# Two expert layers: GpSimd splits hidden rows and follows a written order

### What is the reference?

```python
# x: 8 sequences x 512 rows x 128, float32
x = x + 0.5 * ffn(layernorm(x))      # f = 0 in the kernel
x = x + attn(layernorm(x))           # 16 heads of 8, ternary weights
x = x + 0.5 * ffn(layernorm(x))      # f = 1, the same weights

def ffn(x):                          # T = 4096 rows, 8 experts, each row goes to 2
    probs = softmax(rms_norm(x) @ router_w.T)
    topk_p, topk_i = top_k(probs, 2)
    rw = topk_p / sum(topk_p)
    # each expert takes its first 640 rows, in order of row number
    xg = x[dispatch]                                  # 8 x 640 x 128
    h = silu(xg @ rg) * (xg @ ru)                     # 8 x 640 x 512
    routed = scatter_add((h @ rd) * weight_of_row)
    shared = (silu(x @ sg) * (x @ su)) @ sd           # 4096 x 1024 hidden
    return shared + routed
```

### Which lines change?

- Float32 down products stay in units 0 to 7 alone. The others of `WHOLE` (8 to 23 and 112 to 127) become split units.
- The low parts of `h` in units 8 to 36 and 120 to 127 are made by GpSimd; VectorE makes those of 37 to 119.
- The raw weights of experts 0 and 1 are loaded behind the first two stored chunks of rows. GpSimd makes their two parts a third at a time in units 10 to 15. The counting table gets a tile of its own, shortened to runs of 8.
- Behind the list, GpSimd has a written order of gathers, weight low parts and result writes, with no pacing by units: 30 gathers before the low part of expert 2, and the last ten between later experts.
- GpSimd adds the two read-back rows of each chunk (`sum_back`); VectorE adds one sum to `x` where it added two rows.
- Smaller: the down weights' high part is made at unit 4 for unit 16 (first layer), and constants used once are loaded into a reused tile.

```diff
-WHOLE = (*range(3 * SEG), *range(UNITS - 2 * SEG, UNITS))
+WHOLE = tuple(range(SEG))
 SPLIT = [n for n in range(UNITS) if n not in WHOLE]
 ROUTE = 19
 LIST = ROUTE + 17
-PACE = LIST + 3
+LOW_POOL = [n for n in SPLIT if n < LIST + 1 or n >= UNITS - SEG]
+LOW_DVE = [n for n in SPLIT if n not in LOW_POOL]
+FIRST = SEG + 2
...
-                count_b = wraw2[:].rearrange("p u j i -> p (u j i)")[:, 0:2048].bitcast(BF16).rearrange("p (c t) -> p c t", t=TILES)
+                count_w = t_("count", [P, P * RUN // 2])
+                count_b = bcast_at(count_w[:].bitcast(BF16).rearrange("p (c t) -> p c t", t=RUN), 2, TILES // RUN)
+                by_run = lambda ap: ap.rearrange("p c (g t) -> p c g t", t=RUN)
...
-                    eng.wait_ge(S["lo_made"], S0 + SPLIT.index(n) + 1)
+                    if n in LOW_POOL:
+                        eng.wait_ge(S["lo_by_pool"], f * len(LOW_POOL) + LOW_POOL.index(n) + 1)
+                    else:
+                        eng.wait_ge(S["lo_by_dve"], f * len(LOW_DVE) + LOW_DVE.index(n) + 1)
...
-                            if e < 2:
-                                sp.wait_ge(S["cols_made"], 2 * (f + 1))
-                            elif e < 4:
-                                sp.wait_ge(S["w_first"], 2 * f + e - 1)
-                            else:
+                            if 2 <= e < 4:
+                                sp.wait_ge(S["w_first"], 3 * (2 * f + e - 1))
+                            elif e >= 4:
...
+                            if c < 2:
+                                weights(c)
...
-                        for e in range(NE):
+                        for e in range(2, NE):
                             weights(e)
-                            if f == 0 and e == 1:
+                            if f == 0 and e == 3:
+                                sp.wait_ge(S["cols_made"], 2)
...
-                        def first_weights(e):
-
-                            pool.wait_ge(s_wraw[e], 48 * (f * (NE // 2) + 1))
-                            pool.tensor_copy(ws[e][0][:], wraw[e][:]).then_inc(S["w_first_high"], 1)
-                            pool.wait_ge(S["w_first_high"], 2 * f + e + 1)
-                            for i in range(3):
-                                last = pool.tensor_tensor(ws[e][1][:, i, :], wraw[e][:, i, :], ws[e][0][:, i, :], ALU.subtract)
-                            last.then_inc(S["w_first"], 1)
-
-                        def gather(j):
-                            if j == 0:
+                        def first_weights(e, i):
+
+                            if i == 0:
+                                pool.wait_ge(s_wraw[e], 48 * (f * (NE // 2) + 1))
+                            pool.tensor_copy(ws[e][0][:, i, :], wraw[e][:, i, :]).then_inc(S["w_first_high"], 1)
+                            pool.wait_ge(S["w_first_high"], 3 * (2 * f + e) + i + 1)
+                            pool.tensor_tensor(ws[e][1][:, i, :], wraw[e][:, i, :], ws[e][0][:, i, :], ALU.subtract).then_inc(S["w_first"], 1)
+
+                        def low(n):
+                            at = SPLIT.index(n)
+                            pool.wait_ge(S["h_hi"], S0 + at + 1)
+                            w, r, q = width(n), n % SPLITS, at % SPLITS
+                            pool.tensor_tensor(hs[1][:, q, 0:w], h_[:, r, 0:w], hs[0][:, q, 0:w], ALU.subtract).then_inc(S["lo_by_pool"], 1)
+
+                        def gather_rows(e):
+                            if e == 0:
                                 pool.wait_ge(S["listed"], f + 1)
                                 for c in range(CHUNKS - XR, CHUNKS):
                                     wait_stored(pool, c)
                                 pool.wait_ge(S["wd_stored"], 16 * (f + 1))
-                            pool.wait_ge(S["gu_made"], U0 + PACE + j // 2)
-                            pool.indirect_dma_start(
-                                out=xg[:, j, :], out_offset=None, in_=xn_dram,
-                                in_offset=bass.IndirectOffsetOnAxis(gidx[:, j:j + 1], 0), bounds_check=TILES * P - 1, oob_is_err=False,
-                            ).then_inc(s_xg[j // ST], 16)
-
-                        def split_low(e, part):
-
-                            pool.wait_ge(S["w_high_gu" if part == 0 else "w_high_d"], (NE - 2) * f + e - 1)
-                            rows = (0, 1) if part == 0 else (2,)
-                            for i in rows:
-                                last = pool.tensor_tensor(ws[e % 2][1][:, i, :], wraw[e % 2][:, i, :], ws[e % 2][0][:, i, :], ALU.subtract)
-                            last.then_inc(S["w_low_gu" if part == 0 else "w_low_d"], 1)
+                            for j in range(ST * e, ST * (e + 1)):
+                                pool.indirect_dma_start(
+                                    out=xg[:, j, :], out_offset=None, in_=xn_dram,
+                                    in_offset=bass.IndirectOffsetOnAxis(gidx[:, j:j + 1], 0), bounds_check=TILES * P - 1, oob_is_err=False,
+                                ).then_inc(s_xg[e], 16)
+
+                        def split_low(e):
+
+                            hi, lo, raw = ws[e % 2][0], ws[e % 2][1], wraw[e % 2]
+                            pool.wait_ge(S["w_high_gu"], (NE - 2) * f + e - 1)
+                            pool.tensor_tensor(lo[:, 0, :], raw[:, 0, :], hi[:, 0, :], ALU.subtract)
+                            pool.tensor_tensor(lo[:, 1, :], raw[:, 1, :], hi[:, 1, :], ALU.subtract).then_inc(S["w_low_gu"], 1)
+                            pool.wait_ge(S["w_high_d"], (NE - 2) * f + e - 1)
+                            pool.tensor_tensor(lo[:, 2, :], raw[:, 2, :], hi[:, 2, :], ALU.subtract).then_inc(S["w_low_d"], 1)
+
+                        def sum_back(c):
+
+                            pool.wait_ge(s_back[c], 32 * (f + 1))
+                            pool.tensor_tensor(back[c][:, 0], back[c][:, 0], back[c][:, 1], ALU.add).then_inc(S["r_summed"], 1)
...
-                        for e in range(2):
-                            first_weights(e)
-                        for j in range(NJ):
-                            gather(j)
-                        for part in range(2):
-                            split_low(2, part)
-                        for e in range(NE):
-                            if e + 3 < NE:
-                                split_low(e + 3, 0)
+                        for n in LOW_POOL[:-SEG]:
+                            low(n)
+                            if FIRST <= n < FIRST + 6:
+                                first_weights((n - FIRST) // 3, (n - FIRST) % 3)
+                        for e in range(6):
+                            gather_rows(e)
+                        split_low(2)
+                        put_rows(0)
+                        split_low(3)
+                        put_rows(1)
+                        split_low(4)
+                        gather_rows(6)
+                        split_low(5)
+                        put_rows(2)
+                        split_low(6)
+                        gather_rows(7)
+                        put_rows(3)
+                        split_low(7)
+                        for e in range(4, NE):
                             put_rows(e)
-                            if e + 3 < NE:
-                                split_low(e + 3, 1)
+                        for c in range(CHUNKS):
+                            low(UNITS - SEG + c)
+                            sum_back(c)
...
-                            if f == 0 and n == 16:
+                            if f == 0 and n == 4:
...
-                                dve.tensor_tensor(col1[:, k, :, :], count_b, bcast_at(digits[:, 0, k, :], 1, P), ALU.is_equal)\
+                                dve.tensor_tensor(by_run(col1[:, k, :, :]), count_b, by_run(bcast_at(digits[:, 0, k, :], 1, P)), ALU.is_equal)\
...
-                            dve.wait_ge(s_back[c], 32 * (f + 1))
+                            dve.wait_ge(S["r_summed"], C0 + c + 1)
                             xc = x[:, TPB * c:TPB * (c + 1), :]
                             if c < CHUNKS - 1:
                                 dve.wait_ge(S["x_added"], C0 + c + 1)
-                            mine.link(dve.tensor_tensor(xc, xc, back[c][:, 0], ALU.add))
-                            dve.tensor_tensor(xc, xc, back[c][:, 1], ALU.add).then_inc(S["r_added"], 1)
+                            dve.tensor_tensor(xc, xc, back[c][:, 0], ALU.add).then_inc(S["r_added"], 1)
...
-                            if 1 <= n <= UNITS and n - 1 in SPLIT:
+                            if 1 <= n <= UNITS and n - 1 in LOW_DVE:
...
-                                        pe.wait_ge(S["w_first"], 2 * f + e + 1)
+                                        pe.wait_ge(S["w_first"], 3 * (2 * f + e + 1))
```

More of the change, by code:

```diff
@@ L48 @@
 BEFORE = 6
+RUN = 8
 UNITS = (CHUNKS + NE) * SEG
@@ L59 @@
 LIST = ROUTE + 17
-PACE = LIST + 3
+LOW_POOL = [n for n in SPLIT if n < LIST + 1 or n >= UNITS - SEG]
```

(36 more changed lines are left out.)

### What does the profiler show before the change?

One profiled execution on the slowest core, in us unless ns is written; L12 is line 12 of the kernel. 1 busy time (PEld: TensorE's weight loads), 2 busy tenths in 40 slices (PEclk: granted clock), 3 DMA queues, 4 the chain that ended last, 5 costly groups with the idle time before them and its releaser, 6 DMA issues. The chain is left out here.

```text
span 1077.7 us, 18448 instructions
## 1 busy us (share of the span) xinstructions
PE 942.1 (87%) x6627; PEld 679.6 (63%) x6627; DVE 714.8 (66%) x1423; ACT 580.9 (54%) x959; POOL 383.7 (36%) x366
## 2 busy tenths in 40 slices
PE   3999898799953769999989999999699989959998
PEld 2667688699732445555555555554366668959985
DVE  5437686488496887787777887682243685738856
ACT  3444256477313447867666767747344433637742
POOL 2200377677312106161515341000130007767760
PEclk9999999799985789999999999999889989979999
DMA  7150222231320000000000000000113223222118
GB/s 208 40 176 5 87 75 55 68 100 39 109 72 1 1 1 1 2 1 2 3 3 2 2 2 2 2 2 2 50 40 114 71 42 99 55 61 87 59 40 237
DMA packets 79756, 54.40 MB, mean 50 GB/s; under 512 B 13360, under 2 KB 72368, under 8 KB 79408
## 3 DMA queue, kind: packets, MB, share of 16 engines
q1 hardware_dynamic: 73072, 41.25, 13.0%
q0 software_dynamic: 5120, 10.82, 3.4%
q10 hardware_dynamic: 1472, 1.12, 0.4%
HBM read 32.85 MB, written 20.19 MB: 49 GB/s over the span
## 5 line engine op out<-in xcount | busy, mean ns | idle before, releaser
L756 DVE TENSOR_TENSOR h<-ps,silu 128x512 f32<-128x512 f32 (+1 forms) x256 | 150.7, 589 | 202.5 <-ACT silu L486 199.3
L486 ACT ACTIVATE silu<-ps 128x512 f32<-128x512 f32 (+1 forms) x256 | 132.7, 518 | 279.7 <-PE ps L913 279.3
L1371 DVE TENSOR_REDUCE a_negm<-ps 128x1 bf16<-128x384 f32 (+3 forms) x352 | 217.8, 641 | 67.8 <-PE ps L1465 65.1
L1276 ACT ACTIVATE a_pm<-ps 128x1024 f32<-128x1024 f32 x160 | 164.1, 1028 | 78.1 <-PE ps L1486 76.4
L1463 PE MATMUL ps<-a_kt,a_qt 128*128 128x384 bf16 (+3 forms) x512 | 138.1, 312 | 18.0 <-DVE a_negm L1371 16.1
L1484 PE MATMUL ps<-a_qt,a_kt 128*128 128x384 bf16 (+3 forms) x512 | 116.7, 302 | 8.6 <-DMA a_qt<-a_nmt 4.7
L763 DVE TENSOR_TENSOR h_lo<-h,h_hi 128x320 fp32r<-128x320 f32 (+1 forms) x176 | 114.6, 651 | 0.0
L1463 PEld LDWEIGHTS ps<-a_kt,a_qt 128*128 128x128 bf16 x512 | 51.3, 101 | 95.3 <-DVE a_negm L1371 64.8
L913 PE MATMUL ps<-xgthi,whi 128*128 128x320 f32 x256 | 82.0, 320 | 23.9 <-POOL wlo L409 23.9
L1465 PE MATMUL ps<-mask_qk,ident_b 128*128 128x128 bf16 x512 | 100.6, 226 | 0.0
L1500 PE MATMUL ps<-a_pm,a_v 128*32 128x512 f32 (+3 forms) x1024 | 95.5, 444 | 1.1 <-ACT a_yt L1264 1.1
(11 more groups left out here) (236 smaller groups left out, 1949.2 us busy)
## 6 DMA issues: line engine op xcount, KB each, us to landing
routed_rows<-zero SPq DMA_DIRECT2D x16, 512.0 KB, 5.9
first<-routed_rows SPq DMA_DIRECT2D x20, 256.0 KB, 4.9
xn_rows<-xn SPq DMA_DIRECT2D x16, 256.0 KB, 2.4
wraw<-rg SPq DMA_DIRECT2D x16, 256.0 KB, 2.6
wraw<-ru SPq DMA_DIRECT2D x16, 256.0 KB, 3.0
wraw<-rd SPq DMA_DIRECT2D x16, 256.0 KB, 3.7
wraw<-routed_rows SPq DMA_DIRECT2D x12, 256.0 KB, 4.6
x<-x_in SPq DMA_DIRECT2D x4, 512.0 KB, 9.7
```

Of the source, the lines that this page charges most:

```text
L486: act.activation(s_[:, n % 2, 0:width(n)], ps[:, 2 * (n % 2), 0:width(n)], ACT.Silu).then_inc(S["silu_made"], 1)
L756: dve.tensor_tensor(h_[:, n % SPLITS, 0:w], ps[:, 2 * (n % 2) + 1, 0:w], s_[:, n % 2, 0:w], ALU.mult)\
L1276: act.activation(pm[j % 2][:, c, :], ps[:, bank:bank + 2, :].rearrange("p b c -> p (b c)"), ACT.Exp, scale=SC).then_inc(A["exp_made"], 1)
L1371: dve.tensor_reduce(negm[:, t, h:h + w], src, AX, ALU.max, negate=True).then_inc(A["m_reduced"], 1)
```

### How long did it take before?

| | before |
|---|---|
| time, median of 3 | 1079.19 us |
| profiled execution, its own time | 1079.55 us |
| its span in the profile | 1077.7 us |
| TensorE matmuls busy | 942.1 us (87%) |
| VectorE busy | 714.8 us (66%) |
| ScalarE busy | 580.9 us (54%) |
| GpSimd busy | 383.7 us (36%) |

### Faster or slower?

The edit cost 1.2% of the run time.

The changed kernel takes 1091.62 us (median of 4 runs, 1089.31 to 1091.99) against 1078.54 us before (4 runs): a ratio of 1.0122, 95% interval 1.0105 to 1.0139, some 13 us slower.

What follows compares the result with a forecast made beforehand. TensorE was taken to bound the expert layers, with GpSimd's late low part its longest wait. About 15.6 - 6.5 = 9 us a layer, 18 us in all, plus 2 us from relieving VectorE, gave 1059 us, range 1043 to 1074 us.

Steps and rivals of the forecast that it cites:

- in each of the last eight units a low part and a row sum: Expert layers' last eight units: GpSimd needs 2.5 us against TensorE's 2.26 us a unit, costing about 2 us a layer.
- VectorE is rid of a 0.73 us low part a unit where routing crowds it: Units where routing crowds VectorE: moving the low part of `h` to GpSimd gains 2 us more.
- The early weight parts in units 10 to 15 overfill GpSimd: Units 10 to 15: GpSimd needs about 3.0 us each, a little more than a unit lasts, costing 1 to 2 us.
- The written order covers the wait of 12 us a layer: Third expert's weights: low parts begin about 13 us earlier, removing almost all the wait and about 1 us of slow matmuls a layer.
- The write of the fourth expert's results (expert 3): Behind two late gather groups, it ends some 5 us after VectorE wants the buffer, costing TensorE 3 us a layer.
- A split down product takes 0.70 us in place of 0.86 us: Of 32 newly split units a layer, the 16 early ones save 2.6 us; the last eight's saving is eaten.
- The forecast's strongest way to a slower kernel: GpSimd's subtractions slow beside busy VectorE, delaying tail and result writes: some 15 us a layer back, about 1090 us; slower 0.12.

### Why was the prediction wrong?

The forecast was 1059 us, faster by 20 us; the kernel took 1091.62 us, slower by 13 us.

In what follows, a unit is one of the 128 steps of an expert layer, 128 hidden channels each. A low part is the subtraction that makes the second half of a split hidden row `h`, and a row sum adds the two rows that the experts wrote for one row of `x`. The front is a layer up to its first expert, the tail its last 16 units and what follows them.

**The main cause is the tail of each expert layer, where GpSimd and VectorE work side by side and hold each other up.** With the last 16 units put back as they were (float32 down products, no low parts and no row sums on GpSimd), the kernel took 1077.16 us: 14.5 us less than the changed one, which is more than the whole loss. The tails had grown by 7.8 us in the first layer and 8.5 us in the second (43.4 to 51.9 us).

- *The step that failed: in each of the last eight units a low part and a row sum are 2 x 1.24 = 2.5 us of GpSimd against 2.26 us of TensorE, so about 2 us a layer.* Two things were missed. GpSimd took 2.95 us a unit, since half of its operations rose from 1.28 to 1.7 us beside VectorE. And VectorE's operations with both operands in SBUF rose from 0.69 to as much as 1.76 us beside a GpSimd operation. The second is a cause by itself: with the low parts given back to VectorE, and so only sums on GpSimd, the kernel took 1085.68 us; with the sums given back, and so only low parts on GpSimd, 1085.75 us. In both, GpSimd has one operation a unit and pauses between most of them, and the tail is still some 5 us longer than before (in the first of the two VectorE also stood 2.4 us for rows read back late). A sum by engines kept apart could not show this. The trace before could: 30 of its 128 low parts of the experts' rows (128x320) took 0.79 to 1.23 us, each beside a GpSimd subtraction, and the others about 0.48 us. Two of them, and the GpSimd row beside the first:

```profile
1012.49 1.31 POOL L409 TENSOR_TENSOR wlo<-wraw,whi 128x512 fp32r<-128x512 f32 x1
1012.97 1.20 DVE L763 TENSOR_TENSOR h_lo<-h,h_hi 128x320 fp32r<-128x320 f32 x1
1014.49 0.47 DVE L763 TENSOR_TENSOR h_lo<-h,h_hi 128x320 fp32r<-128x320 f32 x1
```

- *"VectorE is rid of a 0.73 us low part a unit where routing crowds it", 2 us gained.* The 0.73 us is a mean with held ones in it; undisturbed, a low part takes 0.68 us. VectorE was rid of it and paid more: routing steps of 0.43 us took 1.48 us beside GpSimd's subtractions, and in the front of the second layer TensorE's gate and up matmuls came to wait 4.3 us for `h` (0.8 us before). That front grew from 146.8 to 148.8 us. With the low parts of units 8 to 36 back on VectorE it was 146.4 us, and the kernel took 1088.61 us, a difference its runs alone would not settle.
- *The early weight parts in units 10 to 15 overfill GpSimd, 1 to 2 us.* This cost did not show: TensorE waited for a low part of `h` from GpSimd in the tails alone.
- *The written order covers the wait of 12 us a layer, and 1 us of slow matmuls behind it.* The wait of TensorE for the low part of the third expert's weights did vanish. But between the first expert's start and the third's, only 8.2 us were won (36.9 to 28.7 us): GpSimd makes those three low parts back to back, a VectorE subtraction of 0.48 us was held 4.78 us beside them, and TensorE waited 2.6 us for it.
- *The write of the fourth expert's results (expert 3) ends 5 us after VectorE wants that buffer again, 3 us a layer on TensorE.* Right mechanism, nearly right waits, too small a price: VectorE stood 5.4 us for the buffer, TensorE 3.7 us, and from the third expert on 5.8 us were lost in the second layer (73.9 to 79.7 us). Behind that wait six matmuls took 1.60 us that take 0.88 us elsewhere; the mean granted clock was 0.83 from 1021 to 1038 us and 1.00 from 985 to 1000 us, so part of that stretch ran at 1.2 GHz in place of 2.4 GHz. With a third result buffer the kernel took 1083.97 us, 7.6 us less; with that buffer and the tail put back, 1068.60 us.
- *A split down product takes 0.70 us in place of 0.86 us.* Right: a unit bound by TensorE takes 2.10 us, 2.26 us before. In the last eight units it brought nothing, since TensorE did not set their pace.

So, in the second layer: 2.0 us lost in the front, 2.4 us won in the experts in place of some 10 us, 8.5 us lost in the tail, together 8.1 us. In the first: 1.9 us won up to its last sections, 7.8 us lost there. The attention layer between was 1.6 us shorter: 8.1 + 5.9 - 1.6 = 12.4 us, the difference of the two spans.

The forecast's strongest way to a slower kernel named this corner, GpSimd slow beside a busy VectorE, the tail delayed, about 1090 us, at 0.12. Its figure lies near the measured time, with half of the mechanism: what was not seen is that the hold works on VectorE too, and in the tail harder (up to 1.07 us more an operation there, 0.4 us more on GpSimd).

The rows show which operations are held: `h`, with one operand in PSUM, stays at 0.66 to 0.69 us beside any GpSimd operation; additions and subtractions of two SBUF tensors do not. Nor is one SBUF tensor always safe: a bf16 scaling of one tensor by a number per partition took 0.55 us, and 1.60 us where a low part of GpSimd started at 882.28 us.

```profile
878.56 0.55 DVE L732 TENSOR_SCALAR second<-first,cst 128x1280 bf16<-128x1280 bf16 x1
882.31 1.60 DVE L732 TENSOR_SCALAR second<-first,cst 128x1280 bf16<-128x1280 bf16 x1
```

The Trainium skill, page "SBUF — State Buffer", section "SBUF: two separate sides", states such a rule: GpSimd and VectorE share one pair of ports as an exclusive lock, taken for a whole instruction, and VectorE needs it for an operation with two SBUF inputs or in a two-port performance mode. By that rule the addition waits until the low part is through, and the trace agrees: 1.76 us where the addition alone takes 0.69 us.

### What carries over to other kernels?

Work moved from VectorE to GpSimd to relieve VectorE must be priced on both: here one GpSimd subtraction of 1.28 us added up to about 1.07 us to a VectorE operation of two SBUF tensors that met it, more than the 0.68 us that was moved. Before moving, look in the timeline at what the engine left behind does at that moment, and from where it reads, and look in the trace before for operations of one shape that take two different times. And where a reordering brings work forward, follow the buffers of what it puts back: here gathers and low parts went ahead of the write of one expert's results. Of the 8.2 us won 5.8 us were lost again, and a third result buffer, in memory that nothing else used at that time, regained 4.6 us.

### What was not expected of the hardware?

- VectorE's held subtraction of 4.78 us began, by the profile, before the three GpSimd operations beside it (950.39 against 951.09 us) and ended behind the third (955.17 against 954.81 us): it was not let in between them. Beside two such operations the same subtraction took 2.63 us (975.66 us). This does not hold for every run of GpSimd operations: in the tail a row sum followed a low part without a gap (1069.53 us), and VectorE's addition was through by 1070.11 us, while the sum took 1.71 us in place of 1.28 us. What decides it, no run here shows.
- GpSimd is held as well: its low part, 1.28 us undisturbed, took 2.63 us at 885.98 us, while VectorE compared two SBUF tensors of 4096 elements a partition for 2.27 us from 885.17 us.
